# Graph network: source and destination rows of both edge networks in one joined buffer that TensorE transposes without copies

### Which function is being tuned?

```python
# layer 3
e_feat = concatenate([x[src], x[dst], edge_attr], -1)          # 32 + 32 + 32
v = relu(e_feat @ W1 + b1) @ W2 + b2                           # hidden 64
x = layernorm(x + maximum(segment_max(v, dst), x))
# layer 4
en, ev = (x @ W2s + b2s)[src], (x @ W2d + b2d)[dst]            # 2 heads x 32
e = sum(leaky_relu(en + ev, 0.2) * attn, -1)
ee = exp(e - segment_max(e, dst)[dst]); alpha = ee / segment_sum(ee, dst)[dst]
msg = softmax(en * r_feat * alpha, -1)
x = layernorm(x + (x + sum_heads(segment_sum(msg, dst))) @ W1 + b1)
```

### What was edited?

`A_src` and `A_sum` become two views of one buffer, `joined`: in both edge loops a column's 64 words hold the source's 32 and the destination's 32 features (`J_src`, `J_dst`). Until then the rows of 33 words and of 32 words lie behind each other in the same words; six multiplications from the back to the front (`JOIN_PIECES`) bring the source rows to their new place and scale them by `r1`. `spread`, `move_window`, the maxima and the sums write into the views. `bring_rows` and `bring_both` are gone; TensorE transposes from `joined`, and waits for the window that holds the quad, not for the quad. The row of ones that carried the biases of layer 4 is now set once in the transposed buffer. `r3` is divided by the first deviation, as the source rows now are scaled twice. The first norm's squares go to `A_msg`, since `A_sum` is part of the buffer.

```diff
-        src_words = sb("A_src", [P, T * (FEAT + 1)])
-        src_wide = src_words[:].rearrange("p (t f) -> p t f", f=FEAT + 1)
+        joined_words = sb("joined", [P, T * (HF + 1)])
+        src_wide = joined_words[:, 0:T * (FEAT + 1)].rearrange("p (t f) -> p t f", f=FEAT + 1)
         A_src = src_wide[:, :, 0:FEAT]
-        A_sum = sb("A_sum", [P, T, FEAT])
+        A_sum = joined_words[:, T * (FEAT + 1):].rearrange("p (t f) -> p t f", f=FEAT)
+        joined = joined_words[:, T:].rearrange("p (t f) -> p t f", f=HF)
+        J_src, J_dst = joined[:, :, 0:FEAT], joined[:, :, FEAT:HF]
...
+        JOIN_PIECES = [(143, T), (71, 143), (34, 71), (15, 34), (5, 15), (0, 5)]
+        def window_place(layer, q):
+            return [WINDOW_ORDER[layer].index(w) for w, (first, width, _) in enumerate(WINDOWS)
+                    if first <= 4 * q < first + width][0] + 1
...
             def turn_cat(q, slot):
-                pe.wait_ge(e_cat, q + 1)
+                pe.wait_ge(e_cat, window_place(0, quad_of(q)))
                 pe.wait_ge(e_catT, q + 1)
                 for j in range(2):
-                    last = turn(banks[slot][:, j * P:(j + 1) * P],
-                                cat[:, slot, 2 * j:2 * j + 2, :].rearrange("p t f -> p (t f)"), P)
+                    t = 4 * quad_of(q) + 2 * j
+                    last = turn(banks[slot][:, j * P:(j + 1) * P], joined[:, t:t + 2, :].rearrange("p t f -> p (t f)"), P)
...
             def turn_cat3(q, slot):
-                pe.wait_ge(a_cat, q + 1)
+                pe.wait_ge(a_cat, window_place(1, q))
                 pe.wait_ge(a_catT, q + 1)
                 for j in range(4):
-                    last = turn(banks[slot][0:HF + 1, j * P:(j + 1) * P], cat3[:, slot, j, :], P)
+                    last = turn(banks[slot][0:HF, j * P:(j + 1) * P], joined[:, 4 * q + j, :], P)
...
+            step(v.tensor_copy(r3[:], std[:]))
...
-            step(v.reciprocal(r3[:], std[:]))
+            step(v.reciprocal(std[:], std[:]))
+            step(tt(r3[:], r3[:], std[:], ALU.mult))
...
-            spread(A_sum, A_dst, A_msg)
+            for a, b in JOIN_PIECES:
+                step(tt(J_src[:, a:b, :], A_src[:, a:b, :], bcast(r1[:, a:b], FEAT), ALU.mult))
+            spread(J_dst, A_dst, A_msg)
...
                 if k == len(moves):
                     all_of = slice(base, base + width)
-                    step(v.copy_predicated(A_src[:, all_of, :], bcast(masks[0][:, here, :], FEAT), rows[:, all_of, :]))
+                    done(v.copy_predicated(J_src[:, all_of, :], bcast(masks[0][:, here, :], FEAT), rows[:, all_of, :]),
+                         (e_cat, a_cat)[layer], i + 1)
                     return
...
-            def bring_rows(turn, slot):
-                q = quad_of(turn)
-                v.wait_ge(e_turned, turn + 1)
-                v.tensor_copy(cat[:, slot, :, 32:64], quad(A_sum, q))
-                tt(cat[:, slot, :, 0:32], quad(A_src, q), bcast(r1[:, bass.ds(q * 4, 4)], FEAT), ALU.mult).then_inc(e_cat, 1)
             def scale_sources(c):
-                v.wait_ge(e_cat, min(END_QUADS + (c + 1) * CHUNK_QUADS, QUADS))
-                step(tt(chunk(A_src, c), chunk(A_src, c), bcast(chunk(r3, c), FEAT), ALU.mult))
+                v.wait_ge(e_turned, SLOTS + min(END_QUADS + (c + 1) * CHUNK_QUADS, QUADS))
+                step(tt(chunk(J_src, c), chunk(J_src, c), bcast(chunk(r3, c), FEAT), ALU.mult))
...
-                pipeline(v, bring_rows, None, None, None, after=after)
+                pipeline(v, None, None, None, None, after=after)
...
-            step(v.memset(cat3[:, :, :, HF:HF + 1], 1.0))
+            step(v.memset(cat3_rows[HF:HF + 1], 1.0))
...
-            def bring_both(q, slot):
-                v.wait_ge(a_turned, q + 1)
-                v.tensor_copy(cat3[:, slot, :, 0:32], quad(A_src, q))
-                v.tensor_copy(cat3[:, slot, :, 32:64], quad(A_sum, q)).then_inc(a_cat, 1)
...
-                pipeline(v, bring_both, None, score, after=after)
+                pipeline(v, None, None, score, after=after)
```

More of the change, by code:

```diff
@@ L380, in gnn_kernel @@
         cv = carver(work_flat)
-        cat = cv(P, SLOTS, 4, 2 * FEAT)
         catT, hidT2 = cv(P, SLOTS, PAIR), cv(P, SLOTS, PAIR)
@@ L393, in gnn_kernel @@
         cv = carver(tmp_flat)
-        cat3 = cv(P, SLOTS, 4, HF + 1)
         cat3_rows = cv(P, SLOTS, 4 * P)
-        catT3 = cat3_rows[0:HF + 1]
+        catT3 = cat3_rows[0:HF]
         rf = cv(P, SLOTS, 4, HF)
@@ L490, in window_count @@
             return 16 * sum(WINDOWS[w][2] for w in WINDOW_ORDER[layer][i % SLOTS:i + 1:SLOTS])
+        JOIN_PIECES = [(143, T), (71, 143), (34, 71), (15, 34), (5, 15), (0, 5)]
+        assert all(T + HF * a >= (FEAT + 1) * b for a, b in JOIN_PIECES[1:])
+        def window_place(layer, q):
+            return [WINDOW_ORDER[layer].index(w) for w, (first, width, _) in enumerate(WINDOWS)
+                    if first <= 4 * q < first + width][0] + 1
         STEPS = len(moves_of(*WINDOWS[1][1:])) + 1
@@ L929, in norm_steps, with norm @@
                 return square, take_root
-            def norm(of, scale=1.0 / FEAT, bias=eps_t):
-                in_turn(*norm_steps(of, scale=scale, bias=bias))
+            def norm(of, squares):
+                in_turn(*norm_steps(of, squares))
             def square_sources():
@@ L1086, in _ @@
             next_root(THREE_VAR / FEAT, three_eps)
-            norm(A_dst)
+            norm(A_dst, A_msg)
             for slot in range(SLOTS):
@@ L1145, in copy_turned3 @@
                 act.wait_ge(a_mm, q + 1)
-                nc.scalar.copy(catT3[:, slot, :], banks[slot][0:HF + 1, :]).then_inc(a_catT, 1)
+                nc.scalar.copy(catT3[:, slot, :], banks[slot][0:HF, :]).then_inc(a_catT, 1)
             def slope(q, slot):
@@ L2251, in add_layer1 @@
                 return stt(chunk(A_dst, c), chunk(A_tmp, c), 0.25, chunk(A_dst, c), ALU.mult, ALU.add)
-            norm(A_dst, add_layer1, lambda c, ins: ins.then_inc(table_ready, 1), centered=True)
+            in_turn(*norm_steps(A_dst, add_layer1, lambda c, ins: ins.then_inc(table_ready, 1), A_msg, centered=True))
             v.wait_ge(table_ready, parts_until(3))
-            spread(A_sum, A_dst, A_msg)
+            for a, b in JOIN_PIECES:
+                step(tt(J_src[:, a:b, :], A_src[:, a:b, :], bcast(r1[:, a:b], FEAT), ALU.mult))
+            spread(J_dst, A_dst, A_msg)
             v.wait_ge(mlp_in, 32)
@@ L2277, in move_window @@
                     return
+                i = WINDOW_ORDER[layer].index(w)
                 if k == 0:
                     v.wait_ge(wide_in, layer + 1)
-                    i = WINDOW_ORDER[layer].index(w)
                     v.wait_ge(window_rows[layer][i % SLOTS], window_count(layer, i))
@@ L2283, in move_window @@
                     all_of = slice(base, base + width)
-                    step(v.copy_predicated(A_src[:, all_of, :], bcast(masks[0][:, here, :], FEAT), rows[:, all_of, :]))
+                    done(v.copy_predicated(J_src[:, all_of, :], bcast(masks[0][:, here, :], FEAT), rows[:, all_of, :]),
+                         (e_cat, a_cat)[layer], i + 1)
                     return
                 shift, n = moves[k]
-                to = A_src if shift == 1 else rows
+                to = J_src if shift == 1 else rows
                 step(v.copy_predicated(to[:, base + shift:base + shift + n, :][:, ::-1, :],
@@ L2314, in take_maxima @@
                     v.tensor_copy(piece_rows[1 - slot][:, :, 0], piece_rows[slot][:, :, n])
-                done(tt(A_sum[:, at, :], piece_rows[slot].rearrange("p f t -> p t f")[:, 1:n + 1, :], mid(mb2, n), ALU.add),
+                done(tt(J_dst[:, at, :], piece_rows[slot].rearrange("p f t -> p t f")[:, 1:n + 1, :], mid(mb2, n), ALU.add),
                      maxima_taken, i + 1)
@@ L2320, in join_ends @@
                 last = slice(T - ENDS, T)
-                step(tt(carried[:], bcast(joined_pen[:], FEAT), mid(A_sum[:, T - ENDS - 1, :], ENDS), ALU.add))
-                step(tt(A_sum[:, last, :], A_sum[:, last, :], carried[:], ALU.max))
+                step(tt(carried[:], bcast(joined_pen[:], FEAT), mid(J_dst[:, T - ENDS - 1, :], ENDS), ALU.add))
+                step(tt(J_dst[:, last, :], J_dst[:, last, :], carried[:], ALU.max))
             def pass_seam():
@@ L2333, in add_layer2 @@
             def add_layer2(c):
-                step(tt(chunk(A_msg, c), chunk(A_sum, c), chunk(A_dst, c), ALU.max))
+                step(tt(chunk(A_msg, c), chunk(J_dst, c), chunk(A_dst, c), ALU.max))
                 return tt(chunk(A_dst, c), chunk(A_dst, c), chunk(A_msg, c), ALU.add)
@@ L2338, in _ @@
                                                  A_msg, LAST_PIECES)
-            maxima_seam = (A_sum, FEAT, 2, 3, in_first_pen, ALU.add, ALU.max, -BIG)
+            maxima_seam = (J_dst, FEAT, 2, 3, in_first_pen, ALU.add, ALU.max, -BIG)
             before_it = dict(count)
@@ L2391, in _ @@
```

(24 more changed lines are left out.)

### Where does the old version spend its time?

How to read it: one execution, slowest core, us unless ns; L and a number is a source line. 1 busy time by engine, 2 the same in 40 slices (tenths; PEclk the granted TensorE clock), 3 DMA queues, 4 the chain that set the end, 5 groups by cost and what they waited for, 6 DMA issues and landing times.

```text
span 1890.5 us, 14642 instructions
## 1 busy us (share of the span) xinstructions
PE 749.6 (40%) x3676; PEld 565.0 (30%) x3676; DVE 1356.5 (72%) x2592; ACT 487.2 (26%) x1014; POOL 1336.6 (71%) x1923
## 2 busy tenths in 40 slices
PE   7912555541540004616326000555405666762230
PEld 3301222220210003506325000455305566762130
DVE  9955999987999645784665963588764889986700
ACT  7823311110111013413324200234201233433100
POOL 8877888888788775857888378840088806788786
PEclk9955878875885557957668555688656566765565
DMA  8165511111101102412213320000001101110000
GB/s 321 33 208 176 196 32 32 31 26 17 28 17 60 31 19 65 143 50 97 96 66 119 141 112 7 6 21 20 30 12 24 26 23 29 30 32 12 10 10 10
DMA packets 62559, 114.24 MB, mean 60 GB/s; under 512 B 26077, under 2 KB 47112, under 8 KB 61688
## 3 DMA queue, kind: packets, MB, share of 16 engines
q1 hardware_dynamic: 24304, 80.96, 11.9%
q0 software_dynamic: 32192, 12.76, 4.7%
q10 hardware_dynamic: 5960, 19.43, 2.8%
HBM read 60.87 MB, written 55.21 MB: 61 GB/s over the span
## 4 chain that ended last, share of the span: by engine, by line
POOL 53%; DVE 17%; issue 16%; PE 5%; another core or an unknown queue 4%; DMA 2%; ACT 2%; SPq 0%; POOLq 0%; ACTq 0%; DVEq 0%
POOL A_dst L764 12%; POOL A_src L764 12%; POOL out L899 10%; POOL gtmp L754 6%; POOL work L764 4%; POOL out_short L764 3%; POOL A_msg L841 3%; DVE work L1503 3%; DVE A_dst L1503 2%; PE bank L1254 2%; POOL A_msg L764 1%; PE bank L1367 1%; DVE A_msg L2288 1%; DVE stat L1514 1%
## 5 line engine op out<-in xcount | busy, mean ns | idle before, releaser
L754 POOL MEMSET gtmp<- 64x64 f32 x886 | 148.8, 168 | 248.8 <-DMA table<-A_dst 151.6
L1514 DVE TENSOR_REDUCE work<-work 128x80 f32<-128x1280 f32 (+3 forms) x147 | 204.6, 1421 | 89.4 <-issue 41.0
L764 POOL DMA_INDIRECT A_dst<-in_x,dst_i x196 | 224.9, 1147 | 57.4 <-POOL gtmp L754 42.1
L899 POOL DMA_INDIRECT out<-A_dst,out_i x196 | 220.9, 1127 | 59.9 <-issue 30.4
L1329 PE MATMUL bank<-w2fold,work 128*128 128x384 f32 x392 | 183.2, 612 | 169.8 <-DVE work L1503 146.0
L764 POOL DMA_INDIRECT A_src<-x_pos,A_tmp x140 | 147.8, 1056 | 40.5 <-POOL gtmp L754 30.1
L1254 PE MATMUL bank<-ident,work 128*128 128x128 f32 (+1 forms) x294 | 62.7, 325 | 268.4 <-ACTq L1014 139.5
L1329 PEld LDWEIGHTS bank<-w2fold,work 128*128 128x128 f32 x392 | 86.3, 238 | 266.1 <-issue 227.3
L1503 DVE TENSOR_TENSOR work<-bank,work 128x384 f32<-128x384 f32 (+1 forms) x294 | 153.6, 589 | 0.2
L1367 PE MATMUL bank<-nodes_w,small 128*128 128x128 f32 (+1 forms) x784 | 120.9, 313 | 77.4 <-ACT small L1025 57.0
L994 ACT ACTIVATE work<-A_tmp,b1col,w1col 65x256 f32<-65x256 f32 x98 | 58.5, 599 | 318.6 <-PE bank L1329 271.1
(11 more groups left out here) (396 smaller groups left out, 2294.6 us busy)
## 6 DMA issues: line engine op xcount, KB each, us to landing
work<-in_x SPq DMA_DIRECT2D x26, 960.0 KB
x_pos<-A_sum SPq DMA_DIRECT2D x13, 990.0 KB
out<-work ACTq DMA_DIRECT2D x13, 960.0 KB
A_tmp<-ew_turned_rows ACTq DMA_DIRECT2D x49, 130.0 KB
table<-A_dst SPq DMA_DIRECT2D x2, 3136.0 KB
edge_sums<-A_dst SPq DMA_DIRECT2D x2, 3136.0 KB
table<-A_dst SPq DMA_DIRECT2D x13, 448.0 KB
A_tmp<-in_edge_attr_2x SPq DMA_DIRECT2D x49, 112.0 KB
```

The source lines that it names most:

```text
L754: pool.memset(tile, 0.0).then_inc(cleared, 1)
L764: pool.indirect_dma_start(out=column(t), out_offset=None, in_=of, in_offset=bass.IndirectOffsetOnAxis(ap=idx[:, t:t + 1], axis=0), bounds_ ...
L899: pool.indirect_dma_start(out=out, out_offset=bass.IndirectOffsetOnAxis(ap=out_i[:, t:t + 1], axis=0), in_=A_dst[:, t, :], in_offset=None, ...
L1514: return v.tensor_reduce(out=o, in_=a, axis=AX, op=op)
```

### How long did it take before?

| | us |
|---|---|
| time, median of 3 (lowest to highest) | 1885.92 (1884.81 to 1887.07) |
| the profiled execution's own time | 1892.23 |
| its span | 1890.5 |
| VectorE / GpSimd / TensorE / ScalarE busy | 1356.5 / 1336.6 / 749.6 / 487.2 |

### Faster or slower?

The changed kernel takes 1836.57 us (median of 8; 1830.55 to 1839.63) against 1887.31 us for the kernel before on the same chips (median of 8; 1884.81 to 1890.27).

What follows compares the result with a forecast made beforehand. The prediction took VectorE in both edge loops, before the scatter, to bound the path; removing its copies gave 1886 - 18 (layer 3) - 12 (layer 4) = 1856 us, range 1841 to 1871 us.

Steps and rivals of the forecast that it cites:

- everything before the loops: Ahead of both edge loops: only one added multiplication of about 7 us was counted, as hidden, with no saving there.
- the one addition before them: Multiplication over all source rows, before the second window's wait ending at 1209: about 7 us, hidden as VectorE idles half the time.
- Layer 3's loop, forecast at 18 us: Layer 3 edge loop from turn 9 on: 40 turns without copies of 0.51 us, 20 us, taken as 18 us.
- 2 us off for waits: Layer 3 loop: shorter copies partly turn into waits between ScalarE and VectorE, so 20 us of copies became 18 us.
- TensorE cannot run far ahead in layer 3: Layer 3 loop: ScalarE's squares and roots and VectorE wait for each other in fixed order, 12.3 + 7.8 us.
- Layer 4, forecast at 12 us: Layer 4 loop until the first chunk is scaled, at about 1612: some 25 turns of 0.47 us copies, 12 us.
- no net saving: Layer 4: score's 51.1 us waits can swallow some saving, TensorE ahead give back part of 15.9 us behind ScalarE.
- The loops' sum: Both edge loops together: savings of 18 us in layer 3 and 12 us in layer 4, taken off 1886 us.
- the scatter only moves: Scatter after layer 4's loop: GpSimd's own work, 220.9 us busy with idle time nobody's work ends, simply moves.
- The feared rivals: Both loops: ScalarE-VectorE cycle and score's waits absorb both savings, 7 us multiplication lies open: about 1893 us; chance of slower 0.03.

### Why was the prediction right in the loops and wrong in the sum?

The measured gain of 51 us has two causes that do not touch each other. About 32 us come from the two edge loops, where VectorE no longer copies: with the copies put back into the changed kernel the ratio to the kernel before was 0.9900 instead of 0.9728. The other 17 to 19 us come from two stalls of GpSimd ahead of the loops, of 12.92 and 12.91 us where such a DMA else takes 1.0 to 1.3 us. The change removed them by moving what VectorE's scans write beside them, in layer 1 by 16 bytes and in layer 3 into the joined rows: the kernel before with only the move by 16 bytes took 1876.4 us instead of 1893.7 us.

- **The step that failed: everything before the loops was taken as unchanged.** The forecast added up the loops and counted the one addition before them, a multiplication of 7 us, as hidden. But in the kernel before, one indirect DMA of GpSimd lasted 12.92 us and another 12.91 us, each until a sequence of 32 VectorE scans was over; GpSimd's gathers are on the path there, so most of the delay went through to the end. With the buffer that the scans write 16 bytes earlier, the same DMAs took 1.0 to 1.3 us. The signs stood in the trace before: the chain of waits has both, at 573.00 and 1102.39 us, among gathers of mostly 1 to 2 us. They were taken as events outside the change, though nothing had shown that they were. The forecast of 1856 us less these 17 to 19 us is 1837 to 1839 us, and 1836.57 us was measured.
- **The cause is shown from both sides.** Pauses in the scans of the kernel before, with the buffer in its old place, also took 19 us off (ratio 0.9899). Sixteen bytes of padding in the changed kernel, which put the buffer back, brought the first stall back at 12.94 us and cost about 7 us (1 to 12 us by the interval). A chance phase between the engines is not the answer: with the old and the new place the DMA that stalls in the second sequence started 2.80 us after the scans, and took 12.91 us with the old and 1.33 us with the new.
- **Layer 3's loop, forecast at 18 us, came out near it, by another sum.** The stage gained 13.3 us between the two profiled executions, and 13 to 21 us over four executions with copies and two without (237.7 to 243.4 us, and 222.5 to 224.4 us). The forecast took the sum of the durations, 0.51 us a turn for 40 turns, and 2 us off for waits. But in the trace VectorE's next operation starts before the one ahead has ended, so a copy costs its distance to the next start, as these rows of the kernel before show:

```profile
1310.07 0.22 DVE L2299 COPY work<-A_sum 128x128 f32<-128x128 f32 x1
1310.20 0.29 DVE L1503 TENSOR_TENSOR work<-A_src,small 128x128 f32<-128x128 f32 x1
1310.40 1.08 DVE L1503 TENSOR_TENSOR A_src<-A_src,r 128x896 f32<-128x896 f32 x1
```

  The pair takes 1310.40 - 1310.07 = 0.33 us of the engine, and 40 x 0.33 = 13 us; VectorE's busy time in the stretch fell by 13.6 us (128.10 to 114.53). What the stage gained beyond that came out of waits. That 18 us was near is in part luck.
- **That TensorE cannot run far ahead in layer 3 was right.** It no longer waits for VectorE's copies (61.4 us in 21 waits) but for ScalarE, and ScalarE waits in its fixed order for VectorE's centred rows, in the loop's window of the kernel before and then of the kernel after:

```profile
ACT A_msg L922 <- DVE A_dst L1503: 27.6, 8, 7.3
```

```profile
PE bank L1415 <- ACT work L1109: 36.5, 6, 9.7
```

```profile
ACT A_msg L930 <- DVE A_dst L1511: 65.3, 8, 22.7
```

- **Layer 4, forecast at 12 us, gave 17.7 us up to the second chunk's scatter** between the two profiled executions, and 13 to 22 us over the same six. The forecast took the copies of 25 turns, up to about 1612 us, as the time at which the first chunk is scaled. That was misread: GpSimd starts the first chunk's scatter at 1569.78 us, and 1612.66 us is the second chunk's, after 34 pairs of copies (the 1614.52 us given with the profile before for the first scatter is one of the second chunk too). A pair costs less than its durations here as well, 0.28 us from the first copy's start to the start of score, and 34 x 0.28 = 9.5 us. VectorE's busy time up to the second chunk fell by 10.5 us (151.07 to 140.55). Its waits, for which the forecast allowed no net saving, fell by about 7 us, those behind ScalarE from 15.9 to 10.7 us; TensorE had waited for the copies for 87.5 us in 19 waits. What of this came from the shorter work of VectorE and what from TensorE's freedom to run ahead was not tried apart.
- **The loops' sum was right, with errors that nearly cancel:** 18 + 12 = 30 us forecast, 31 us between the two traces, 32 us by the run with the copies. The price of a copy was too high, the number of turns in layer 4 too low, and the saving in waits was left out.
- **That the scatter only moves was right:** 267 us from the second chunk to the last scatter but one with copies, 265 to 266 us without, whatever came before.
- **The feared rivals did not come.** The six multiplications are 7.5 us and lie ahead of a wait of VectorE for gathers anyway (18.7 us for the second window's); the waits between VectorE and ScalarE in layer 3 stayed at about 20 us (12.3 + 7.8 before, 11.0 + 8.7 after).

### What carries over to other kernels?

Before forecasting a change that moves buffers, look down the list of equal operations for one that lasts many times its neighbours, and see what the engine beside it does in that time; such a stall can depend on where a buffer lies. Long runs of VectorE operations on two SBUF inputs next to GpSimd's indirect DMAs may be worth a short pause every few operations: here it gave 19 us for seven pauses in each of three sequences, two of which had stalled GpSimd. Price a removed operation by the distance between starts, not by its duration.

### What did the runs show of the hardware?

An indirect DMA of GpSimd that starts beside one long VectorE operation with two SBUF inputs ends 0.9 us after it: 7.23 us beside a subtraction of means of 6.69 us, in the kernel before and, within 0.01 us, in the other kernels. Beside a sum of 6.68 us over one input, just ahead of it, the DMAs took 1.00 us.

```profile
673.01 7.23 POOL L764 DMA_INDIRECT A_dst<-in_x,dst_i  x1 [0.27 <-POOL gtmp L754]
```

```profile
672.67 6.69 DVE L1503 TENSOR_TENSOR A_src<-A_src,small 128x6272 f32<-128x6272 f32 x1
```

The Trainium skill, "SBUF — State Buffer", section "Who interferes with whom", says that such an operation contends with a GpSimd instruction that reads SBUF, through a read interface that the two engines share, and that this sharing is an exclusive lock. The trace agrees for the single operation, and not with the probe that the section tells of, in which a `tensor_tensor` did not stall a DMA: here one did, for 7.23 us. In the two stalls GpSimd stayed blocked not over one instruction but over some 28 scans of 0.46 us in a row, and 16 bytes decided on it.

The stall came at byte 67488, and neither at 67472 nor, in the one trace there is of it, at 67504. It also did not come in the third sequence of the kernel before, which writes to byte 67488 as well but reads another buffer. So the place of the output is not the only condition, and the mechanism behind it is open: which of the scans' streams meets which of GpSimd's accesses was not tried.
